# Split first-layer query products and re-spaced VectorE side work in a two-layer cross-attention kernel

## The chip, the cores and the metric

The kernel runs on one core of one Trainium2 chip. The metric is the device time of one execution in microseconds (us), from the first to the last instruction with what the launch adds around it; several runs are taken and their median counts.

## What is computed

Four sequences of 512 rows with 256 features pass through two layers. Cut to what matters here:

```python
# layer 0 (8 heads of 256), context of 1601 rows with 192 features
Q = x @ Wq;  K = ctx @ Wk;  V = ctx @ Wv          # per head
x = norm(softmax(Q @ K.T / 16) @ V @ Wo + x) * gamma + beta
# layer 1 (16 heads of 16)
x = attn(norm1(x), norm1(x)) @ o1 + x             # self-attention, 512 keys
x = attn(norm2(x), ctx) @ o2 + x                  # cross-attention, 1601 keys
x = geglu_ff(norm3(x)) + x                        # ff 1024
# each layer 1 weight is first rounded to 8 bits and back
```

## The kernel before

**Setup.** Layer 0 multiplies query and key weights ahead of time. For each pair of heads (`for r in range(4)`) TensorE forms the 256 x 192 product of the two weights per head (L844) and the product of value and output weights (L850). VectorE copies the first from PSUM to `abuf` (L1465, L1466, the last 64 columns twice), SyncE stores it in device memory (L440), and it copies the second to `wb` (L1468). Between these copies VectorE splits the first context (`split_context_low`) and reduces each layer 1 weight to its range (L1478); GpSimd turns the ranges into steps and rounds the weights. SyncE's queue is in order: the stores of r = 1 stand behind all loads of layer 1 weights.

**Layer 0.** A loop runs over four batches, and in each over eight heads. One head has 13 tiles of 128 keys. For each tile TensorE does five products for the scores (L934 to L938, operands of type float32r), ScalarE two exponentials (L1248, L1249), VectorE adds to `acc` (L1565) and subtracts to get the rounded-off part `pl` (L1567), and TensorE does five products with the keys two tiles later (`values`, L949 to L953). The projection of the next head (`q_project`, L903) is put behind the scores of tile 0: four products of the whole-precision `abuf` and `xT` of 512 columns each. VectorE splits its result (`split_head`, L1493 to L1501) behind tile 0. For tiles 3 to 10 the maxima of the next head are formed (L917, L918, VectorE L1507). At the end of a head VectorE takes the reciprocal of the sums (L1586) and scales the result (L1589 to L1597) before it turns to tile 0 of the next head. The values of tile 0 and of tile 1 need `pl` of that tile. Heads that begin and end a batch differ: the first has no reciprocal ahead of it, the last has no projection and no maxima in it.

**Between two batches** TensorE projects the context to the keys and values of layer 1 (L997 to L1005), ScalarE and VectorE split these (L1274, L1278, L1624, L1616), and then the output product (L1015) runs beside the projection (`first_project`, L861) and the maxima (L878, L879) of the next batch's first head.

**Layer 1.** It is one written-out order of 272 places, a place being one tile of 128 keys for a group of four heads: 64 places of self-attention (4 per unit), then 208 of cross-attention (13 per unit). In a place TensorE does four score products (L1189), among them the maxima products, "chunks", of a later unit (L1146), then the values of the tile before (L1173), then side work from a table `PLACE` (turns L1050, projections L1059 and L1070, outputs L1080 and L1092). Chunks go round three PSUM banks, so the fourth chunk of a place needs VectorE's maximum (L1785) of the first. All side products share one other bank. VectorE takes all maxima of a place and then does the side work (`side`): the rounded-off parts (`turned_low`, `rest`, `low`), the residual (`add_to_residual`, L1743), the gate (`cube`, `gated`), `hidden` (L1754), the norms in parts, the reciprocals. The norm is in four parts: statistics, start value, three Newton steps of three small instructions in one place (L1671 to L1673), and the result. At the end a tail of side products runs without attention beside it.

## Time and profile before

| what | value |
|---|---|
| median of three runs | 2859.2 us (2858.96 to 2868.27) |
| the profiled execution's own time | 2847.16 us |
| its span, first to last instruction | 2845.2 us |
| busy share PE, DVE, ACT, POOL | 90%, 75%, 46%, 10% |
| mean granted TensorE clock, share of full speed | 0.959 |

PE is TensorE, PEld its weight load, DVE VectorE, ACT ScalarE, POOL GpSimd, SPq the queue of SyncE. The spans 0 to 110 us are setup, 110 to about 1600 us layer 0, 1670 to 1990 us the self-attention places, 1990 to 2770 us the cross-attention places, and the rest the tail.

### The profile page before, as it was taken

The numbers are of one execution on the slowest core, as the hardware profiler recorded it, in microseconds if no ns is written. First come the engines' busy times: TensorE is split into PE (matmuls) and PEld (weight loads), VectorE is DVE, ScalarE is ACT, GpSimd is POOL, SyncE is SP. The second block draws the span as 40 slices with busy tenths as digits, with TensorE's granted clock in tenths as the row PEclk, the third lists the DMA queues.
The fourth block names the chain that finished last, engine by engine and source line by source line (L and its number), as shares of the span: only waits on it lengthen the run. The fifth ranks groups of instructions, "written<-read, shape, count | busy, mean of one in ns | idle before, by whom it ended". The sixth has DMA issues, their size and how long they took to land.

```text
span 2845.2 us, 36135 instructions
## 1 busy us (share of the span) xinstructions
PE 2565.1 (90%) x11964; PEld 1580.5 (56%) x11964; DVE 2128.4 (75%) x3882; ACT 1299.1 (46%) x2340; POOL 288.9 (10%) x168
## 2 busy tenths in 40 slices
PE   4699998999989999899999557888999999999988
PEld 3577876877767787677777412322222333333226
DVE  3798876888877888768887487788887776867743
ACT  0133333333342333523334145666677666766771
POOL 2695002000020000100000100000000000000000
PEclk7799999999999999999999778999999999999999
DMA  8000402001020010120000343352413122212101
GB/s 271 8 8 4 149 12 106 18 7 42 12 96 27 4 42 15 41 78 8 7 0 11 126 148 115 99 143 67 116 56 90 48 51 64 65 34 64 50 1 39
DMA packets 133512, 166.59 MB, mean 59 GB/s; under 512 B 40920, under 2 KB 102108, under 8 KB 133088
## 3 DMA queue, kind: packets, MB, share of 16 engines
q1 hardware_dynamic: 133376, 164.84, 19.0%
q8 instruction: 78, 1.28, 0.2%
q14 instruction: 58, 0.48, 0.1%
HBM read 104.51 MB, written 64.75 MB: 59 GB/s over the span
## 4 chain that ended last, share of the span: by engine, by line
PE 73%; DVE 19%; issue 3%; ACT 2%; SPq 1%; DMA 1%; DVEq 0%; POOL 0%; ACTq 0%; POOLq 0%
PE ps L1173 7%; PE ps L1146 6%; DVE nmp L1785 6%; PE ps L1189 5%; DVE nm L1785 3%; PE ps L949 3%; PE ps L903 3%; PE ps L934 3%; PE ps L938 3%; PE ps L950 3%; PE ps L936 3%; PE ps L951 3%; PE ps L935 3%; PE ps L937 3%; PE ps L953 3%; PE ps L952 3%
## 5 line engine op out<-in xcount | busy, mean ns | idle before, releaser
L1406 ACT ACTIVATE pe<-ps 128x512 f32<-128x512 f32 x1088 | 595.1, 603 | 354.9 <-PE ps L1189 352.9
L1248 ACT ACTIVATE pt<-ps 128x512 f32<-128x512 f32 x416 | 248.7, 598 | 874.0 <-PE ps L938 817.3
L1785 DVE TENSOR_REDUCE nmp<-ps 128x1 f32<-128x401 f32 x1024 | 510.6, 566 | 170.3 <-PE ps L1146 169.9
L1146 PE MATMUL ps<-ks,qs 96*128 96x401 bf16 (+1 forms) x1280 | 425.1, 357 | 88.7 <-DVE nm L1785 35.3
L1565 DVE TENSOR_TENSOR acc<-acc,pt 128x512 f32<-128x512 f32 x384 | 272.6, 710 | 209.1 <-ACT ph L1249 202.0
L1189 PE MATMUL ps<-qs,ks 104*128 104x512 bf16 x1088 | 414.2, 389 | 13.0 <-ACT pe L1406 10.7
L1146 PEld LDWEIGHTS ps<-ks,qs 96*128 96x128 bf16 x1280 | 125.7, 98 | 358.4 <-DVE nmp L1785 216.9
L1507 DVE TENSOR_REDUCE nmp<-ps 128x1 f32<-128x402 f32 x512 | 271.2, 567 | 26.3 <-PE ps L879 25.9
L1567 DVE TENSOR_TENSOR pl<-pt,ph 128x512 fp32r<-128x512 f32 x416 | 290.2, 698 | 0.0
L1249 ACT ACTIVATE ph<-ps 128x512 fp32r<-128x512 f32 x416 | 246.7, 593 | 0.0
L1189 PEld LDWEIGHTS ps<-qs,ks 104*128 104x128 bf16 x1088 | 105.1, 99 | 237.2 <-ACT pe L1406 138.5
L1173 PE MATMUL ps<-pe,vg 128*32 128x512 f32 x1664 | 224.7, 608 | 0.6 <-ACT pe L1406 0.5
L1785 DVE TENSOR_REDUCE nm<-ps 128x1 f32<-128x512 f32 x256 | 158.4, 681 | 48.1 <-PE ps L1146 47.8
L949 PE MATMUL ps<-ph,keyhl 128*128 128x512 f32 x416 | 180.9, 435 | 9.1 <-DVE pl L1567 9.1
L934 PE MATMUL ps<-qa_hi,cA_hi 128*128 128x512 f32 x416 | 176.3, 424 | 3.2 <-DVE qbm L1523 3.1
L950 PE MATMUL ps<-pl,keyhl 128*128 128x512 f32 x416 | 164.8, 396 | 0.0
L938 PE MATMUL ps<-qbm,cBm 67*128 67x512 f32 x416 | 164.7, 396 | 0.0
L951 PE MATMUL ps<-ph,keylo 128*128 128x512 f32 x416 | 164.3, 395 | 0.0
L936 PE MATMUL ps<-qa_hi,cA_lo 128*128 128x512 f32 x416 | 163.5, 393 | 0.0
L935 PE MATMUL ps<-qa_lo,cA_hi 128*128 128x512 f32 x416 | 163.3, 393 | 0.0
L937 PE MATMUL ps<-qb,cB 128*128 128x512 f32 x416 | 163.1, 392 | 0.0
L953 PE MATMUL ps<-pl,keyhl 128*128 128x512 f32 x416 | 162.9, 392 | 0.0
(227 smaller groups left out, 4010.8 us busy)
## 6 DMA issues: line engine op xcount, KB each, us to landing
ks<-stack_kx SPq DMA_DIRECT2D x64, 364.0 KB, 6.4
stack_kx<-stk SPq DMA_DIRECT2D x48, 416.0 KB
abuf<-scr_a SPq DMA_DIRECT2D x32, 256.0 KB, 2.6
ks<-stack_k SPq DMA_DIRECT2D x64, 112.0 KB, 3.8
vc<-values_x SPq DMA_DIRECT2D x16, 416.0 KB, 8.4
stack_q<-stg SPq DMA_DIRECT2D x48, 128.0 KB
stack_k<-stg SPq DMA_DIRECT2D x48, 128.0 KB
qs<-stack_q SPq DMA_DIRECT2D x16, 384.0 KB, 5.0
```

The source lines that it names most:

```text
L934: pe.matmul(o, cA_hi[:, key], qa_hi[p][:], start=True, stop=False)
L938: pe.matmul(o, cBm[:, key], qbm[p][0:DB + 3, :], start=False, stop=True).then_inc(s["qk_done"], 1)
L949: pe.matmul(bank(2), keyhl[:, k, 0:P], e[:], start=first, stop=False)
L950: pe.matmul(bank(2), keyhl[:, k, 0:P], f[:], start=False, stop=False)
L1146: pe.matmul(bank(CHUNK_BANKS[slot % CHUNK_DEPTH], kn), qs[0:MROW, u % QSLOTS, i, span(P * q, P)], keys(u, i, MROW, k0, kn), start=True, st ...
L1173: mm = pe.matmul(ps[span(32 * i, 32), VALUE_BANK, :], v, pe1[:, (tile + i) % 8, :], start=(k == 0), stop=(k == tiles_of(u) - 1))
L1189: pe.matmul(bank(SCORE_BANKS[n % SCORE_DEPTH]), keys(u, i, NSTK, P * k, P), qs[0:NSTK, u % QSLOTS, i, :], start=True, stop=True).then_inc( ...
L1406: sc.activation(pe1[:, n % 8, :], ps[:, SCORE_BANKS[n % SCORE_DEPTH], :], ACT.Exp) \
L1507: dve.tensor_reduce(nmp[:, i // 4, i % 4:i % 4 + 1], ps[:, 4 + (2 + i) % 4, 0:MC0], AX.X, ALU.max, negate=True).then_inc(s["w_free"], 1)
L1565: dve.tensor_tensor(acc[:], acc[:], pt[:, k % 2, :], ALU.add)
L1567: dve.tensor_tensor(pl[k % 3][:], pt[:, k % 2, :], ph[k % 3][:].bitcast(F32), ALU.subtract) \
L1785: dve.tensor_reduce(dst, ps[:, o, 0:m], AX.X, ALU.max, negate=True).then_inc(s["c_free"], 1)
```

## The change

Three things change together.

1. Layer 0 query projections. `abuf` holds two parts of the product of weights: the part rounded to float32r, written by ScalarE, and the rest, written by VectorE with a subtraction. `xT` is split the same way, once per batch. Each whole-precision product becomes three float32r products (high by high, high by low, low by high), 12 in place of 4 per head. The stored and loaded parts are twice as large. ScalarE's split of the first context is moved behind three rounds of the setup.
2. VectorE's side work in a place of layer 1 is cut in three: norm parts and reciprocals behind a quarter of the chunks, residual, gate and hidden behind half, and the rounded-off parts, `cube` and the norms' statistics at the end.
3. A norm has six parts, one Newton step in each of three places; the table of places moves later by up to two, or starts earlier, to fit.

```diff
-SELF_AT = {1: -12, 2: 2, 3: 14}
+SELF_AT = {1: -16, 2: 0, 3: 12}
-CROSS_AT = {0: 28, 1: 43, 2: 60, 3: 76}
+CROSS_AT = {0: 28, 1: 44, 2: 60, 3: 76}
-NORM_PARTS = 4
+NORM_PARTS = 6
-    for name, d in (("a.t0", 9), ("a.t1", 11), ("a.q0", 13), ("a.k0", 15), ("a.q1", 17), ("a.k1", 19),
-                    ("a.v0", 18), ("a.v1", 20)):
+    for name, d in (("a.t0", 13), ("a.t1", 15), ("a.q0", 17), ("a.k0", 19), ("a.q1", 21), ("a.k1", 23),
+                    ("a.v0", 22), ("a.v1", 24)):
...
-    for name, d in (("b.o0", 0), ("b.o1", 2), ("b.t0", 8), ("b.t1", 10), ("b.x0", 12), ("b.x1", 14)):
+    for name, d in (("b.o0", 0), ("b.o1", 2), ("b.t0", 9), ("b.t1", 11), ("b.x0", 13), ("b.x1", 15)):
...
-    for name, d in ([("c.o0", 0), ("c.o1", 2), ("c.t0", 7), ("c.t1", 9)] + [(f"c.g{c}", 11 + 2 * c) for c in range(FC)] +
-                    [(f"c.h{c}", 16 + 2 * c) for c in range(FC)] + [("c.y0", 33), ("c.y1", 36)]):
+    for name, d in ([("c.o0", 0), ("c.o1", 2), ("c.t0", 9), ("c.t1", 11)] + [(f"c.g{c}", 13 + 2 * c) for c in range(FC)] +
+                    [(f"c.h{c}", 18 + 2 * c) for c in range(FC)] + [("c.y0", 35), ("c.y1", 38)]):
...
-                sp.dma_start(abuf[h % 2][:], scr["a"][h]).then_inc(s[f"a_loaded{h % 2}"], 16)
+                sp.dma_start(abuf[h % 2][:].bitcast(F32), a_parts[h]).then_inc(s[f"a_loaded{h % 2}"], 16)
...
+            def project_rows(i, p):
+                for k in range(2):
+                    high, low = (abuf[p][:, k, part, span(P * i, P)] for part in range(2))
+                    pe.matmul(bank(4 + i), high, xT_hi[:, k, :], start=(k == 0), stop=False)
+                    pe.matmul(bank(4 + i), high, xT_lo[:, k, :], start=False, stop=False)
+                    mm = pe.matmul(bank(4 + i), low, xT_hi[:, k, :], start=False, stop=(k == 1))
+                return mm
...
+            def split_x_high(before):
+                sc.wait_ge(s["xt_loaded"], before * 16 + 16)
+                sc.activation(xT_hi[:], xT[:], ACT.Copy).then_inc(s["xt_hi"], 1)
+            for r in range(4):
+                if r == 3:
+                    split_x_high(0)
+                    sc.wait_ge(s["pads_ready"], 1)
+                    split_context_high(0, rawA0, rawB0)
+                for h in range(2):
...
+                    sc.activation(abuf[h][:, :, 0, 0:DL], a, ACT.Copy)
+                    sc.activation(abuf[h][:, :, 0, DL:D], a[:, :, P:DL], ACT.Copy).then_inc(s["a_hi"], 1)
...
+            def split_x_low(before):
+                dve.wait_ge(s["xt_hi"], before + 1)
+                dve.tensor_tensor(xT_lo[:], xT[:], xT_hi[:].bitcast(F32), ALU.subtract).then_inc(s["xt_lo"], 1)
...
                 for i in range(2):
                     dve.memset(stk[i][:, :, CHK[3][0] + CHK[3][1]:NKP], 0.0)
+                if not last:
+                    split_x_low(b + 1)
...
-                elif part == 2:
-                    for _ in range(3):
-                        then(dve.tensor_tensor(rt[:], ry[:], ry[:], ALU.mult))
-                        then(dve.tensor_tensor(rt[:], rt[:], hv[:], ALU.mult))
-                        then(dve.scalar_tensor_tensor(ry[:], rt[:], 1.5, ry[:], ALU.add, ALU.mult))
+                elif part < NORM_PARTS - 1:
+                    then(dve.tensor_tensor(rt[:], ry[:], ry[:], ALU.mult))
+                    then(dve.tensor_tensor(rt[:], rt[:], hv[:], ALU.mult))
+                    then(dve.scalar_tensor_tensor(ry[:], rt[:], 1.5, ry[:], ALU.add, ALU.mult))
...
-                    for v, n in CHUNKS_AT[now]:
+                    chunks = CHUNKS_AT[now]
+                    for m, (v, n) in enumerate(chunks):
+                        if m == len(chunks) // 4:
+                            side_early(now)
+                        if m == len(chunks) // 2:
+                            side_middle(now)
                         chunk_maximum1(v, n)
...
-                    side(now)
+                    if not chunks:
+                        side_early(now)
+                        side_middle(now)
+                    side_late(now)
```

## Rows read from the trace of the kernel before

**Rows 1.** The page, section 1: span and busy time by engine.
```profile
span 2845.2 us, 36135 instructions
PE 2565.1 (90%) x11964; PEld 1580.5 (56%) x11964; DVE 2128.4 (75%) x3882; ACT 1299.1 (46%) x2340; POOL 288.9 (10%) x168
```

**Rows 2.** Waits of TensorE, 1670 to 1990 us: total us, times, longest.
```profile
PE ps L1146 <- DVE nm L1785: 25.7, 25, 2.8
...
PE ps L1059 <- DVE xres L1743: 1.4, 2, 0.9
```

**Rows 3.** Waits of TensorE, 1990 to 2770 us.
```profile
PE ps L1146 <- DVE nmp L1785: 27.9, 31, 1.8
...
PE ps L1059 <- DVE act L1754: 6.1, 8, 0.8
```

**Rows 4.** Stretch view, 1670 to 1990: length, PE, PEld, DVE, ACT, POOL, clock, DMA.
```profile
1670.00:1990.00 320.00, 266.09 (x1316) 95.69 (x1314) 260.26 (x553) 198.64 (x348) 17.30 (x8) 0.93 0.36 104
```

**Rows 5.** Chain that ended last, 570 to 590 us: start, length, what.
```profile
574.53 3.44 PE ps L903 x8
...
578.20 0.24 PE ps L935
```

**Rows 6.** Timeline round one head's start, VectorE and TensorE: start, length.
```profile
572.25 3.36 DVE L1586 RECIPROCAL rec<-ps 128x512 f32<-128x512 f32 x1 [0.57 <-PE ps L960]
...
582.35 0.68 DVE L1567 TENSOR_TENSOR pl<-pt,ph 128x512 fp32r<-128x512 f32 x1
...
583.19 0.40 PE L949 MATMUL ps<-ph,keyhl 128*128 128x512 f32 x1
```

**Rows 7.** Timeline, other heads: one late, a batch's first, a batch's last.
```profile
247.03 0.87 DVE L1567 TENSOR_TENSOR pl<-pt,ph 128x512 fp32r<-128x512 f32 x1
...
247.95 0.50 PE L949 MATMUL ps<-ph,keyhl 128*128 128x512 f32 x1 [0.39 <-DVE pl L1567]
...
499.54 0.68 DVE L1567 TENSOR_TENSOR pl<-pt,ph 128x512 fp32r<-128x512 f32 x1
...
501.68 0.40 PE L949 MATMUL ps<-ph,keyhl 128*128 128x512 f32 x1
...
782.67 0.80 PE L949 MATMUL ps<-ph,keyhl 128*128 128x512 f32 x1 [1.75 <-DVE pl L1567]
```

**Rows 8.** Timeline between batches 1 and 2, VectorE and TensorE.
```profile
816.98 1.06 DVE L1624 TENSOR_TENSOR kr<-ps,stk 128x402 f32<-128x402 f32 x2
...
843.86 0.50 PE L878 MATMUL ps<-cA_hi,qa_hi 128*128 128x402 f32 x1 [2.86 <-DVE qbm L1501]
```

**Rows 9.** Groups by line: busy us, mean ns, idle before.
```profile
L1454 DVE TENSOR_TENSOR cA_lo<-rawA,cA_hi 128x1601 fp32r<-128x1601 f32 x4 | 7.3, 1826 | 5.8 <-ACT cA_hi L1230 5.8
L1406 ACT ACTIVATE pe<-ps 128x512 f32<-128x512 f32 x1088 | 595.1, 603 | 354.9 <-PE ps L1189 352.9
```

**Rows 10.** Stretch view of the setup, last column GB/s.
```profile
10.00:20.00 10.00, 8.84 (x39) 7.67 (x39) 2.47 (x5) 2.26 (x2) 2.26 (x1) 1.00 1.06 359
```
**Rows 11.** VectorE's timeline in the setup.
```profile
50.16 0.56 DVE L1465 COPY abuf<-ps 128x384 f32<-128x384 f32 x1 [25.22 <-DMA scr_a<-abuf]
...
65.39 0.96 DVE L1468 COPY wb<-ps 128x768 f32<-128x768 f32 x1 [0.61 <-PE ps L850]
...
92.21 0.69 DVE L1493 CAST qa_hi<-ps 128x512 fp32r<-128x512 f32 x1
```

**Rows 12.** Timeline, Newton steps of a third norm and the chunk behind.
```profile
2225.77 0.15 DVE L1671 TENSOR_TENSOR rt<-ry 128x4 f32<-128x4 f32 x1
...
2227.53 2.50 DVE L1785 TENSOR_REDUCE nmp<-ps 128x1 f32<-128x401 f32 x5
...
2228.17 0.34 PE L1146 MATMUL ps<-ks,qs 96*128 96x401 bf16 x1 [1.69 <-DVE nmp L1785]
```

**Rows 13.** Timeline, hidden part of the feed-forward and the product behind.
```profile
2281.66 0.74 DVE L1754 SCALAR_TENSOR_TENSOR act<-ps,ff1b,act 128x512 f32<-128x512 f32 x1
...
2282.46 0.50 PE L1059 MATMUL ps<-xhi,w 128*128 128x512 f32 x1 [0.77 <-DVE act L1754]
```

More of the change, by code:

```diff
@@ L255, in program @@
         ph = [place(f"ph{i}", [P, NQ], F32R, pt_at + 2048 * (2 + i)) for i in range(3)]
-        abuf = [place(f"abuf{p}", [P, 2, D], F32, pt_at + 12288 + 2048 * p) for p in range(2)]
+        region(4096)
+        abuf = [place(f"abuf{p}", [P, 2, 2, D], F32R, pt_at + 12288 + 4096 * p) for p in range(2)]
         rawA0 = place("rawA0", [P, NK], F32, pt_at)
@@ L853, in _ @@
             pe.wait_ge(s["ident_ready"], 1)
+            def project_rows(i, p):
[5 more added lines that the diff above has]
+                return mm
             def first_project(b):
[L857 removed]
+                pe.wait_ge(s["xt_lo"], b + 1)
                 pe.wait_ge(s["a_loaded0"], b * (4 * 16) + 16)
                 for i in range(2):
[L860 to L863 removed]
+                    project_rows(i, 0).then_inc(s["w_full"], 1)
             def first_chunk(b, i):
@@ L901, in q_project @@
                     for i in range(2):
-                        for k in range(2):
-                            mm = pe.matmul(bank(4 + i), abuf[p][:, k, span(P * i, P)], xT[:, k, :],
-                                           start=(k == 0), stop=(k == 1))
-                        mm.then_inc(s["w_full"], 1)
+                        project_rows(i, p).then_inc(s["w_full"], 1)
                 def max_chunk(j, h, i):
@@ L1610, in layer0_batch @@
                     dve.memset(stk[i][:, :, CHK[3][0] + CHK[3][1]:NKP], 0.0)
+                if not last:
+                    split_x_low(b + 1)
                 def low(n):
@@ L1827, in side @@
                         for st in "bc":
[L1828 to L1831 removed]
+                            if PLACE[b, st + ".o1"] + 1 + part == now and part:
                                 norm(b, st, part)
@@ L1835, in side, with side_middle, side_late @@
                         reciprocals(a)
+            def side_middle(now):
+                for key in SIDE:
+                    what = key[1][0:3]
+                    if PLACE[key] + 1 == now and what in ("b.o", "c.o"):
+                        add_to_residual(key)
+                    if PLACE[key] + 3 == now and what == "c.g":
+                        gated(key)
+                    if PLACE[key] + 1 == now and what == "c.h":
+                        hidden(key)
+                    if PLACE[key] + 2 == now and what == "c.y":
+                        add_to_residual(key)
+            def side_late(now):
+                for key in SIDE:
+                    what = key[1][0:3]
+                    if PLACE[key] + 1 == now and key in TURN_INDEX:
+                        turned_low(key)
+                    if PLACE[key] + 1 == now and key in SPLIT_INDEX:
+                        rest(key)
+                    if PLACE[key] + 1 == now and what == "c.g":
+                        cube(key)
+                for key in SPLITS:
+                    if PLACE[key] + 2 == now:
+                        low(key)
+                for b in range(NB):
+                    for st in "bc":
+                        if PLACE[b, st + ".o1"] + 1 == now:
+                            added((b, st + ".o0"))
+                            added((b, st + ".o1"))
+                            norm(b, st, 0)
             def unit(u):
```

52 lines of the change are left out of this document (16 added, 36 removed).

## Prediction

> **What bounds the kernel now.** I read the page first: in a span of 2845.2 us TensorE is busy 90% and VectorE 75% [rows 1]. So an average says TensorE; what a change is worth is decided by which of the two ends last at the place where it sits. Next the waits of TensorE by stage. In the self-attention places of layer 1 it waits 25.7 us for VectorE's maxima, in 25 waits [rows 2], in the cross-attention places 27.9 us in 31 waits, and 6.1 us for `hidden` [rows 3]. The stretch view of the self-attention places shows neither engine full: TensorE busy 266 of 320 us, VectorE 260, and a granted clock of 0.93 [rows 4]. There the two hold each other up in turn, and some of the time passes at the lower of the clock's two levels (1.2 of 2.4 GHz).
>
> For layer 0 the view that matters is the chain that ended last: it runs through TensorE alone, with the projection as one piece of 3.44 us [rows 5]. That looks like a direct gain. The timeline round the same piece says otherwise [rows 6]: VectorE works without a gap from the reciprocal at 572.25 to the end of the second `pl` at 583.03 (582.35 + 0.68), and TensorE's values of tile 1, which need that `pl`, start at 583.19. The chain shows TensorE, but VectorE is only a tenth of a microsecond behind it.
>
> **The projections, part by part.** Four whole-precision products take 3.44 us [rows 5], 0.86 each. A float32r product of 512 columns follows the one before after 0.23 us: the piece of L935 in the same view is 0.24, its neighbours 0.23. Twelve take 12 x 0.229 = 2.75 us, so TensorE has 0.69 us less to do per head. Where it goes:
>
> - Heads inside a batch, 6 x 4 = 24. TensorE comes to the values of tile 1 0.69 us earlier, but `pl` is ready no earlier: VectorE's row from the reciprocal to `pl` has no wait for the projection in it, and the reciprocal itself waits for the sums of the head before. In a head where TensorE does wait, it goes on 0.05 us after `pl` ends (247.03 + 0.87 = 247.90, and 247.95); in the steady head the gap is 0.16 us (583.03 to 583.19) [rows 6, 7]; so 0.11 us can be gained. Against it, the first product after a wait is recorded 0.50 us long where one that did not wait has 0.40 [rows 6, 7]: 0.1 us goes again. Gain 24 x 0 = 0, bounds 24 x -0.1 to 24 x 0.11: -2.4 to 2.6.
> - The first head of a batch has no reciprocal ahead. Its `pl` of tile 1 ends at 500.22 and the values start at 501.68 [rows 7]: 1.4 us of slack hold the whole 0.69. For three batches 3 x 0.69 = 2.1 us gained. The fourth, the very first head, runs at the lower clock, where 12 products at twice 0.229 (5.5) and 4 at twice 0.86 (6.9) compete with a slack I did not count: taken as nothing, bound 1.4.
> - The projection between batches stands ahead of a wait of 2.86 us for VectorE (L878) [rows 8]: nothing. Bound: the 0.69, three times.
> - The last head of each batch has no projection even now, and there TensorE waits 1.75 us for VectorE's `pl` [rows 7]. That is what all heads would look like with a projection of no length at all.
>
> The Trainium skill, "FP8 and Floating Point Precision", section "TensorE Precision Notes", says that true FP32 takes four passes through the array; by it three products of parts save a quarter, 0.86 us per head, and 28 x 0.86 = 24 us in all. The pieces of the chain give 0.69 and, as said, a path that does not pass it on.
>
> **What the split adds in layer 0.** `split_x_low` is a subtraction of 1024 columns, both inputs in SBUF. The same kind takes 1826 ns for 1601 columns, so 1024 x 1.14 = 1.17 us [rows 9]. It stands between the memset of the padding and `kr` at 816.98, which now follows the memset with no idle time of its own [rows 8]; TensorE's key products wait on `kr` (PSUM banks), ScalarE's evictions on those, and the split of the next context on them. So VectorE's chain between batches is 1.12 us longer (1.17 less the 0.05 by which two instructions overlap), three times: 3.4 us lost. Bounds 0 and 6. ScalarE's `split_x_high` (about 1 us, 1024 columns at 603 ns for 512 [rows 9]) lies beside VectorE's memset and subtraction; if that cover is gone, 3 us more.
>
> The Trainium skill, "SBUF — State Buffer", section "Who interferes with whom", says that a VectorE instruction with two SBUF inputs is shut out while GpSimd reads SBUF. By it the new subtraction could take several us. GpSimd's work between batches starts only when the last key product is out, later than the subtraction, so the sum leaves it out.
>
> **The setup.** VectorE's copies of r = 2 wait 25.22 us for the stores of r = 1 [rows 11]. These stand in SyncE's queue behind loads that run at 359 GB/s [rows 10]. The stores of r = 0 grow by 0.52 MB: 0.52 / 0.359 = 1.5 us later. The store itself grows by 0.26 MB: 0.7. ScalarE's rounding of 512 columns comes ahead of VectorE's subtraction, 0.6 by [rows 9], and `split_x_low` adds 1.2. Sum 4.0. VectorE's idle 0.61 ahead of the last copy to `wb` [rows 11] takes 0.6 of it: 3.4 us lost, as VectorE is busy from there through the ranges and GpSimd's steps to the first head at 92.21. Bounds: 1.2 (bytes hidden) and 7.
>
> Layer 0 and setup: 3.4 + 3.4 - 2.1 = 4.7 us slower.
>
> **VectorE's side work.** First what the three places don't do. TensorE's fourth chunk of a place needs the maximum of that place's first chunk. Between the first maximum of one place and that of the next stand the same instructions, in whatever order; so the wait for a maximum is not shortened by the order within a place. What helps is a place with less in it, or a result that comes sooner:
>
> - Newton steps. Nine small instructions take 1.76 us, from 2225.77 to the next maximum at 2227.53, and the fourth chunk waits 1.69 [rows 12]. With three in a place, 1.17 us leave it. Eleven norms have this in the loop. Three are like that row: 3 x 1.17; two more in the cross-attention places wait less, about the mean of 0.9 [rows 3], and I take half: 3.5 + 0.9 = 4.4 us. Six in self-attention: mean wait 25.7 / 25 = 1.0 [rows 2], where VectorE is nearly full and two thirds of it come back: 6 x 0.67 = 4.0.
> - `hidden`. It ends at 2282.40 and the next projection, which waits for the bank, starts at 2282.46 after 0.77 idle [rows 13]. Behind half the chunks it ends some 1.5 us sooner (three maxima of 0.5), more than the wait. 6.1 us in 8 waits [rows 3], and 0.1 for each restart: 6.9.
> - The residual in the middle: 1.4 [rows 2], with restarts 1.6.
> - Clock. 0.07 of 320 us [rows 4] is a deficit of 22 us; a tenth of it back: 2.1.
>
> Layer 1: 4.4 + 4.0 + 6.9 + 1.6 + 2.1 = 19.0 us faster. Bounds: nothing (all of it returns as other waits, and 4 us are lost), and 40, if half of the 25.7 and of the clock's deficit go besides (13 + 8). The later places of the table cost nothing: their users are two units away.
>
> **Sum.** 4.7 - 19.0 = -14.3 us. The profiled execution took 2847.16 us around a span of 2845.2; it becomes 2833. The median of the runs shown is 12 us above it; 2859.2 - 14.3 = 2845.
>
> **Rivals.**
>
> 1. The projection reaches the path. If VectorE is less late than the timeline shows, 24 x 0.69 = 17 us more come back: 2828. For it: the chain of the page passes L903 in each head. Against it: the last heads' waits. Chance 0.06. By the four passes that the Trainium skill counts (the same page on precision) it would be an estimate of 2845 - 24 + 2 = 2823.
> 2. Self-attention comes unstuck. Side work in the gaps lets the two engines hold each other less, and the clock stays up: 13 + 8 = 21 us more, 2824. For it: neither is full and the clock is 0.93. Against it: the argument on order. Chance 0.20.
> 3. Slower: chunk banks. With early work ahead of the second maximum, TensorE's next first chunk waits for it, ahead of its scores, and ScalarE's four exponentials (4 x 0.6) start late. It decides where early work exceeds what TensorE does between (values 1.0 and 0.4 of score and chunk, less one maximum of 0.6): from 0.8 us on. Parts of norms with 1.2 to 2.5 us stand in about 20 self-attention places: 20 x 1.2 = 24 us, and the 7.7 of gains there are gone: 2845 + 32 = 2877. For it: VectorE busy 260 of 320. Against it: where TensorE also has side work the gap is twice as wide. Chance 0.12.
> 4. Layer 1 gives nothing: each wait removed shows up as another, since VectorE's work is the same. Then only layer 0 is left: 2859 + 5 = 2864. Chance 0.14.
>
> The forecast has 0.48, and its own range is 2836 to 2856.
>
> **How the numbers follow.** A measurement tells 0.5% (14.3 us) from no change: below 2844.9 is faster, above 2873.5 slower. Of the forecast's 0.48 I give 0.20 to faster and 0.28 to the middle; rivals 1 and 2 are faster, rival 4 the same, rival 3 slower: 0.46, 0.42, 0.12. The range runs from rival 2 with 4 us of the unknown terms on its side (2820) to rival 4 with 2 us against it (2866); outside it are nearly all of rival 3, and the tails of 1, 2 and 4.
>
> **What would show it.** L903's place holds 336 float32r products 0.23 us apart and ends 0.7 us sooner; in all 24 heads TensorE waits 0.5 to 0.6 us for `pl` ahead of the values of tile 1, and a head's period stays within 0.1 of before. First heads have no such wait. The first head's split comes at about 96 in place of 92.21, and `kr` between batches 1.1 us after where the memset ends. In layer 1 the waits for `hidden` are gone, the 1.69 behind Newton steps is about 0.5, and the sum of waits for maxima falls by 6 to 10 us, no more. Wrong would be: the head's period 0.6 shorter (rival 1); 1670 to 1990 us shorter by over 15 (rival 2); first chunks waiting (rival 3).

## The result and the profile after

| what | before | after |
|---|---|---|
| median of three runs, us | 2859.2 | 2885.0 (2883.65 to 2886.07) |
| ratio | 1 | 1.010, 95% interval 1.0073 to 1.0128 |
| span of the profiled execution, us | 2845.2 | 2882.9 |
| mean granted TensorE clock | 0.959 | 0.953 |

The change made the kernel 25.8 us slower. The forecast was 14.3 us faster; of the rivals, only the third (slower, 2877) is near. The page of the changed kernel, which answers to [rows 1]:

```profile
span 2882.9 us, 36452 instructions
PE 2569.0 (89%) x12092; PEld 1609.2 (56%) x12092; DVE 2136.3 (74%) x3886; ACT 1309.5 (45%) x2360; POOL 294.0 (10%) x168
```

The span is 37.7 us longer and TensorE only 3.9 us busier: 34 us of it are idle time of TensorE. (The 37.7 are more than the 25.8 of the medians, because the profiled execution of the kernel before lies 12 us under its median.) To place the loss I cut the traces at the same events: the first product of the row maxima (L1155 before, L1161 after) of units 0, 16 and 31, the bounds of self-attention and cross-attention. Before, they start at 1668.04, 1990.15 and 2737.48 us; after, at 1676.08, 2023.71 and 2773.86. The stretch view of the two stages (length, busy time of PE, PEld, DVE, ACT, POOL, granted clock, DMA share, GB/s), changed kernel first:

```profile
1676.08:2023.71 347.63, 278.35 (x1321) 99.83 (x1321) 262.23 (x553) 201.38 (x350) 17.93 (x8) 0.88 0.34 98
2023.71:2773.86 750.15, 700.31 (x3770) 237.48 (x3770) 577.68 (x1238) 509.42 (x917) 34.95 (x24) 1.00 0.22 61
```

and the kernel before, cut in the same way:

```profile
1668.04:1990.15 322.11, 267.10 (x1320) 96.16 (x1320) 260.41 (x553) 200.13 (x349) 17.30 (x8) 0.92 0.36 106
1990.15:2737.48 747.33, 701.80 (x3769) 239.07 (x3769) 577.45 (x1238) 508.89 (x917) 34.39 (x24) 0.99 0.22 61
```

Up to layer 1 the changed kernel is 8.0 us late, in self-attention it loses 25.5 more, in cross-attention 2.8. TensorE's 1,320 products of self-attention take 11 us more of busy time at a granted clock of 0.88 in place of 0.92, and the waits grow. The waits of TensorE in self-attention (1676 to 2024 us), which answer to [rows 2]:

```profile
PE ps L1152 <- DVE nm L1817: 25.0, 32, 2.7
PE ps L1076 <- DVE sr L1755: 8.3, 2, 5.2
PE ps L1161 <- DVE nm L1817: 6.8, 11, 1.4
```

and in cross-attention (2024 to 2774 us), to [rows 3]:

```profile
PE ps L1152 <- DVE nmp L1817: 37.3, 48, 1.8
```

L1152 is the chunk (L1146 before), L1161 the row maxima (L1155 before), L1076 the projection of values (L1070 before), which waits until `rest` has read the one side bank. The kernel before had, for the last two:

```profile
PE ps L1070 <- DVE sr L1725: 4.0, 2, 2.0
PE ps L1155 <- DVE nm L1785: 1.0, 5, 0.2
```

Taken over all projections and outputs, the waits for `sr` in self-attention are 22.9 us after the change and 13.8 before. The waits for `hidden` (6.1 us in [rows 3]) are gone, but those for maxima rose from 27.9 to 37.3 us where the prediction had them fall.

The head of layer 0, VectorE and TensorE, which answers to [rows 6]. First VectorE:

```profile
575.85 3.36 DVE L1617 RECIPROCAL rec<-ps 128x512 f32<-128x512 f32 x1 [0.57 <-PE ps L966]
...
585.95 0.68 DVE L1598 TENSOR_TENSOR pl<-pt,ph 128x512 fp32r<-128x512 f32 x1
```

then TensorE in the same head, the end of the scores of tile 3, the chunks, and the values of tile 1:

```profile
585.07 0.39 PE L944 MATMUL ps<-qbm,cBm 67*128 67x512 f32 x1
585.48 0.45 PE L923 MATMUL ps<-cA_hi,qa_hi 128*128 128x402 f32 x1
585.77 0.35 PE L924 MATMUL ps<-cBm,qmm 65*128 65x402 f32 x1
...
586.68 0.50 PE L955 MATMUL ps<-ph,keyhl 128*128 128x512 f32 x1 [0.19 <-DVE pl L1598]
```

`pl` still ends 10.8 us after the reciprocal begins (586.63), and the values start 0.05 behind it, at 10.83 after the reciprocal where it was 10.94. The time that TensorE has less to do is now spent in a gap ahead of the chunks (0.41 from start to start, where two products stand 0.23 apart) and in the wait of 0.19.

### The profile page after: what moved, and what is told of

Read it like the earlier page. It is cut to its first block, busy times and chain, and to the rows that moved or that the text cites. A ratio compares the mean times of both kernels' runs of the same rounds, so it can differ in the third digit from the quotient of the medians.

```text
span 2882.9 us, 36452 instructions
## 1 busy us (share of the span) xinstructions
PE 2569.0 (89%) x12092; PEld 1609.2 (56%) x12092; DVE 2136.3 (74%) x3886; ACT 1309.5 (45%) x2360; POOL 294.0 (10%) x168
## 3 DMA queue, kind: packets, MB, share of 16 engines
q1 hardware_dynamic: 133376, 175.32, 19.8%
## 4 chain that ended last, share of the span: by engine, by line
PE 63%; DVE 25%; issue 5%; ACT 3%; DMA 2%; SPq 2%; DVEq 0%; POOL 0%; ACTq 0%; POOLq 0%
PE ps L1179 8%; PE ps L1152 6%; DVE nmp L1817 5%; PE ps L1195 5%; DVE rec L1617 4%; PE ps L955 3%; DVE nm L1817 3%; PE ps L956 3%; PE ps L957 3%; PE ps L1065 3%; PE ps L959 3%; PE ps L958 3%; PE ps L923 3%; PE ps L924 3%; PE ps L940 3%
## 5 line engine op out<-in xcount | busy, mean ns | idle before, releaser
L1152 PE MATMUL ps<-ks,qs 96*128 96x401 bf16 (+1 forms) x1280 | 427.8, 359 | 101.3 <-DVE nmp L1817 42.1
L1152 PEld LDWEIGHTS ps<-ks,qs 96*128 96x128 bf16 x1280 | 126.0, 98 | 386.1 <-DVE nmp L1817 239.4
L1538 DVE TENSOR_REDUCE nmp<-ps 128x1 f32<-128x402 f32 x512 | 271.8, 569 | 24.7 <-PE ps L888 24.1
L955 PE MATMUL ps<-ph,keyhl 128*128 128x512 f32 x416 | 184.2, 443 | 15.0 <-DVE pl L1598 15.0
L940 PE MATMUL ps<-qa_hi,cA_hi 128*128 128x512 f32 x416 | 165.4, 398 | 3.2 <-DVE qbm L1554 3.1
L958 PE MATMUL ps<-ph,keyhl 128*128 128x512 f32 x416 | 163.3, 393 | 0.0
```

Of the source, the lines that this page charges most:

```text
L940: pe.matmul(o, cA_hi[:, key], qa_hi[p][:], start=True, stop=False)
L955: pe.matmul(bank(2), keyhl[:, k, 0:P], e[:], start=first, stop=False)
L1152: pe.matmul(bank(CHUNK_BANKS[slot % CHUNK_DEPTH], kn), qs[0:MROW, u % QSLOTS, i, span(P * q, P)], keys(u, i, MROW, k0, kn), start=True, st ...
L1538: dve.tensor_reduce(nmp[:, i // 4, i % 4:i % 4 + 1], ps[:, 4 + (2 + i) % 4, 0:MC0], AX.X, ALU.max, negate=True).then_inc(s["w_free"], 1)
```

## The experiments

Each kernel was timed in five rounds against the kernel before on the same chip, whose median was 2855.75 to 2857.88. Fifteen kernels ran, in four sets. Stage lengths come from one profiled execution each. Two tables, of medians and of stage lengths, gather the ones that matter most at the end of this section.

### Which part loses

Four kernels, each the kernel before with one part of the change. The layer 0 part alone (`project_rows`, the splits, `a_parts`; layer 1 untouched):

> The kernel before with the layer 0 part of the change alone: query projections as three products of parts, and the splits they need; layer 1 as before. In the trace of the changed kernel layer 1 begins 8.0 us later than in the trace of before. Both theories say: 5 to 8 us slower than before (3.8 in the setup, 3 to 4 between batches, the heads at 40.76 us each as before). If instead it is 0 or faster, the projection reached the path and all of the loss is in layer 1.

Measured: 8.3 us slower, ratio 1.0028 (1.001 to 1.0047).

The three places alone:

```diff
-                    side(now)
+                        if m == len(chunks) // 4:
+                            side_early(now)
+                        if m == len(chunks) // 2:
+                            side_middle(now)
...
+                    side_late(now)
```

> The kernel before with VectorE's side work of layer 1 in three places alone; four norm parts and the old table. Theory A (the order costs: work ahead of the later maxima of a place delays them, and the rounded-off parts at the very end keep the one side bank longer): 12 to 25 us slower than before, lost in self-attention. Theory B (the table and the six norm parts cost, by new collisions in a place): 5 to 9 us faster than before, by the hidden waits that go.

Measured: 24.7 us slower, ratio 1.0090 (1.0068 to 1.0111), as theory A said.

The table and the six norm parts alone (`NORM_PARTS = 6`, one Newton step per part, the later `PLACE`):

> The kernel before with six norm parts and the later table alone; side work in its old order behind all maxima of a place. Theory A: 0 to 6 us faster (the 1.69 us waits behind Newton steps shrink, nothing else changes). Theory B: 12 to 25 us slower, lost in self-attention.

Measured: 3.8 us faster, ratio 0.9988 (0.9973 to 1.0004). Theory B falls. The trace shows where its gain stops. In three cross-attention units the period falls by 3.8 (51.24 to 47.47 us, for one), more than the 1.17 us per norm that I had. The two units behind each of them get 1.8 and 1.1 us longer with the later table, and self-attention is 328.5 us long in place of 322.1. The three parts add up to 8.3 + 24.7 - 3.8 = 29.2 us, near what the whole change costs.

The three places in cross-attention only:

```diff
+                        if now >= 64 and m == len(chunks) // 4:
+                            side_early(now)
+                        if now >= 64 and m == len(chunks) // 2:
+                            side_middle(now)
...
+                    if not (now >= 64):
+                        side(now)
+                        continue
```

> The three places in the 208 cross-attention places alone; the 64 self-attention places keep the old order; four norm parts, old table. Both theories: 5 to 9 us faster (the waits for hidden go, 6.1 us and their restarts). If theory A holds in cross-attention too, the gain is under 3 us; set against the order in all places, the difference is the price of the order in self-attention: 20 us or more by A, nothing by B.

Measured: 7.7 us slower, ratio 1.0023 (1.0008 to 1.0039). The forecast of both theories missed, and theory A holds in cross-attention too: that stage is 755.2 us long in place of 747.3 although the waits for `hidden` are gone, as TensorE's waits for maxima rise from 27.9 to 35.6 us. The rest of the order's 24.7 lies in self-attention (17 by the medians; in the trace of the three places that stage is 345.7 us long).

### Which of the three places

The norm parts and the reciprocals early, nothing else:

```diff
+                        if m == len(chunks) // 4:
+                            side_early(now)
...
-                    side(now)
+                    side_middle(now)
+                    side_late(now)
```

> The kernel before with the norm parts and reciprocals alone moved behind a quarter of a place's maxima; everything else behind all maxima as before. The order alone made it 24.7 us slower (2880.95 against 2856.27). Theory A1 (work ahead of the second maximum delays the maxima of the place, and the next place's first chunks wait for their banks): 18 to 28 us slower, as much as the whole order. Theory A2 (the rounded-off parts at the end hold the side bank): 0 to 8 us slower.

Measured: 33.3 us slower, ratio 1.0124 (1.0102 to 1.0147), more than either theory said.

Residual, gate and `hidden` in the middle, nothing else:

```diff
+                        if m == len(chunks) // 2:
+                            side_middle(now)
...
-                    side(now)
+                    side_late(now)
+                    side_early(now)
```

> The kernel before with residual, gate and hidden alone behind half of the maxima; the rest behind all maxima, rounded-off parts first, as before. A1 and A2: the waits for hidden (6.1 us and 8 restarts) and for the residual (1.4 us) go, and no norm part is ahead of a maximum: 6 to 9 us faster. If moving anything ahead of a maximum costs what it saves, 2 us either way.

Measured: 11.6 us faster, ratio 0.9953 (0.9936 to 0.9969), more than forecast; the trace is 3.6 us shorter in self-attention and 8.1 in cross-attention.

All behind the maxima, in the change's sequence:

```diff
-                    side(now)
+                    side_early(now)
+                    side_middle(now)
+                    side_late(now)
```

> All side work behind all maxima of a place, but in the order of the change: norm parts, then residual, gate and hidden, then the rounded-off parts. Nothing delays a maximum within its place; only the rounded-off parts come later. A1: 0 to 6 us slower. A2: 12 to 25 us slower.

Measured: 14.5 us slower, ratio 1.0054 (1.0036 to 1.0071). So A1 and A2 are both true, each chiefly in its own stage. With the block behind all maxima, self-attention is already 344.6 us long, nearly as long as with the early place (345.6): there the loss is that the rounded-off parts come behind the norm parts. TensorE's waits for `sr` in that stage show it: 13.8 us in the kernel before and in the one with the middle alone, 22.7 with the block and 23.0 with the early place. Cross-attention is 750.8 with the block and 763.5 with the early place: there the loss is that the norm parts come ahead of maxima (waits for maxima 27.3 and 34.2 us). The sizes are less sure than the causes: the block's trace is 6 us above its kernel's median, which is only 14.5 us above before, and with the early place the waits of the row maxima in self-attention grow too (L1155: 5.0 us, 0.6 with the block, 1.0 before).

One place of self-attention shows the first mechanism. The kernel with the block, unit 2, VectorE and TensorE:

```profile
1699.86 1.37 DVE L1676 TENSOR_SCALAR xres<-xres,mv,ry 128x256 f32<-128x256 f32 x4
1701.27 0.75 DVE L1725 SCALAR_TENSOR_TENSOR sr<-ps,fold,stg 128x512 f32<-128x512 f32 x1
1702.08 0.80 PE L1059 MATMUL ps<-xhi,wk 128*128 128x512 f32 x1 [2.48 <-DVE sr L1725]
1702.67 0.63 PE L1059 MATMUL ps<-xlo,wk 128*128 128x512 f32 x1
1703.10 0.63 PE L1059 MATMUL ps<-xhi,wk 128*128 128x512 f32 x1
```

and the same place before:

```profile
1695.65 0.74 DVE L1725 SCALAR_TENSOR_TENSOR sr<-ps,fold,stg 128x512 f32<-128x512 f32 x1
...
1696.44 0.50 PE L1059 MATMUL ps<-xhi,wk 128*128 128x512 f32 x1 [1.06 <-DVE sr L1725]
1696.78 0.39 PE L1059 MATMUL ps<-xlo,wk 128*128 128x512 f32 x1
1697.01 0.40 PE L1059 MATMUL ps<-xhi,wk 128*128 128x512 f32 x1
```

The result part of a norm (1.37 us) now stands ahead of `sr`; the projection waits for the bank 2.48 us where it waited 1.06, 1.42 more. Behind the wait the products follow each other after 0.43 us, before after 0.23: TensorE came out of the longer wait at the lower clock (granted clock 1.00 up to 1701.7 us, 0.50 from there to 1708.4). The whole unit in the stretch view, with the block:

```profile
1689.71:1716.41 26.70, 19.45 (x81) 7.62 (x82) 20.00 (x47) 12.06 (x23) 0.00 (x0) 0.81 0.16 47
```

and before:

```profile
1685.49:1706.08 20.59, 15.07 (x81) 5.99 (x81) 19.45 (x47) 13.13 (x25) 0.00 (x0) 1.00 0.20 59
```

6.1 us longer: 2.9 are the two bank waits of the unit (2.48 and 2.87 in place of 1.06 and 1.36), and TensorE's same 81 products take 4.4 us more busy time with the clock at 0.81; a wait of 1.0 for a maximum at the unit's end is gone. Over the whole stage with the block, PE is busy 283.1 us where it was 267.1, at a granted clock of 0.87 in place of 0.92: in this execution 16 of the 22.5 us lost are longer busy time of the same products. The Trainium skill, "TensorE: Matmul & The Clock Gate", section "HAM oscillation — how this bites in real kernels", describes a loop in which a wait in every round, there for DMA, sends TensorE back to the slow level each time. This trace agrees, here with waits for VectorE: 0.81 against 1.00 for one unit.

### A version that beats both, and one that looked as if it would

Six parts and the later table, with the middle place and the norm parts last:

> Six norm parts and the later table (3.8 us faster alone), with residual, gate and hidden in the middle of a place, the norm parts behind all maxima. If the two gains add up and only the early norm parts cost: 9 to 13 us faster than before, the best version so far. If not: like the table alone, 2 to 5 us faster.

Measured: 14.2 us faster, ratio 0.9959 (0.9942 to 0.9975); the gains nearly add up (3.8 + 11.6 = 15.4).

The same with six parts and the later table for the feed-forward's norms only:

```diff
-NORM_PARTS = 4
+NORM_PARTS, C_PARTS = 4, 6
-... [("c.o0", 0), ("c.o1", 2), ("c.t0", 7), ("c.t1", 9)] ...
+... [("c.o0", 0), ("c.o1", 2), ("c.t0", 9), ("c.t1", 11)] ...
```

> Residual, gate and hidden in the middle of a place (11.6 us faster alone), and six norm parts with the later table for the three norms of the feed-forward alone; the self-attention places keep four parts and the old table. In the traces the six parts took 3.8 us out of each of three cross-attention units (51.2 to 47.4) and the later table put 1 to 2 us back into each of the units behind, while the self-attention places became 6 to 9 us longer. If this is right: self-attention 318 to 319 us long as with the middle alone, and 13 to 20 us faster than before, the best version. If the longer self-attention places were chance: like the version with six parts everywhere, 14 us faster.

Measured: 2839.6 us, 16.1 us faster, ratio 0.9940 (0.9921 to 0.9960), the fastest that does all of the computation. Its reason is only half borne out. Cross-attention is 734.4 us long, but self-attention is 329.6 in this profile and not 318.6, though its program is the same there as in the version with the middle alone: with this program that stage varied by 11 us between two executions. With the old order of side work it varied less, and there the table does cost: 321.0 to 324.0 us in the six traces with the old table, 328.5 and 328.7 in the two with the new one. It is open whether this version is faster than the one with six parts everywhere: the intervals of the two overlap.

The rounded-off parts moved ahead instead, to the middle:

```diff
                         if m == len(chunks) // 2:
                             side_middle(now)
+                            side_late(now)
```

> As the version with residual, gate and hidden in the middle (11.6 us faster than before), with the rounded-off parts and cube moved to the middle too; norm parts behind all maxima; four parts, old table. The side bank comes free up to two maxima sooner, and the maxima behind are later by the length of the parts. If in self-attention the side bank is what ends last: self-attention 310 to 316 us long (318.6 without), 14 to 20 us faster than before. If the maxima are: self-attention 322 to 335 us long, 0 to 10 us slower than without.

Measured: 32.2 us slower, ratio 1.0121 (1.0099 to 1.0142), far more than either branch of the forecast. Self-attention is 323.3 us long; the loss is in cross-attention, 777.3 where the middle alone has 739.3. The side bank comes free sooner, and TensorE's waits for `sr` fall from 13.8 to 3.3 us, but its waits for the maxima of chunks rise from 26.0 to 36.0: self-attention gains nothing (318.6 with the middle alone). In cross-attention `cube`, `turned_low` and the norms' statistics ahead of maxima cost 38 us; new there are 8.0 us in which the row maxima wait for VectorE.

### What sets a head of layer 0

Only the high by high products:

```diff
-                    pe.matmul(bank(4 + i), high, xT_hi[:, k, :], start=(k == 0), stop=False)
-                    pe.matmul(bank(4 + i), high, xT_lo[:, k, :], start=False, stop=False)
-                    mm = pe.matmul(bank(4 + i), low, xT_hi[:, k, :], start=False, stop=(k == 1))
+                    mm = pe.matmul(bank(4 + i), high, xT_hi[:, k, :], start=(k == 0), stop=(k == 1))
```

> The layer 0 part of the change alone with the products high by high only: 4 float32r products per head in place of 12, so the parts' other products are left out of the computation. TensorE has 1.8 us less per head than with 12 and 2.5 us less than the kernel before. VectorE's chain sets the head: period stays 40.76 us (0.1 less at most), and the kernel is 4 to 9 us slower than before, like the layer 0 part alone. Rival, TensorE's work sets the head: 24 x 1.8 = 44 us faster than the layer 0 part alone, 36 us faster than before.

Measured: 10.6 us slower than before, ratio 1.0036 (1.0019 to 1.0053), a little more than forecast. With 8 products less per head not a microsecond came back. Two heads of it (the starts of the reciprocal), and where TensorE's time went:

```profile
996.09 3.36 DVE L1615 RECIPROCAL rec<-ps 128x512 f32<-128x512 f32 x1 [0.57 <-PE ps L964]
1036.85 3.36 DVE L1615 RECIPROCAL rec<-ps 128x512 f32<-128x512 f32 x1 [0.57 <-PE ps L964]
...
1043.83 0.49 PE L953 MATMUL ps<-ph,keyhl 128*128 128x512 f32 x1 [1.47 <-DVE pl L1596]
1047.68 0.50 PE L953 MATMUL ps<-ph,keyhl 128*128 128x512 f32 x1 [0.19 <-DVE pl L1596]
```

1036.85 - 996.09 = 40.76, the period of before; TensorE waits for `pl` instead.

VectorE's chain shortened, TensorE's work as before:

```diff
-                    dve.reciprocal(rec[:], ps[:, 7, :]).then_inc(s["rec_done"], 1)
+                    dve.reciprocal(rec[:, 0:NQ // 2], ps[:, 7, 0:NQ // 2]).then_inc(s["rec_done"], 1)
```

> The kernel before with the reciprocal of layer 0 taken over 256 of its 512 columns (the other half of the rows is left unscaled): VectorE has 1.7 us less at the start of each head, whole-precision projection as before. If VectorE's chain sets the head by 0.05 to 0.16 us, TensorE is the bound at once: period 40.5 to 40.7 us, 2 to 8 us faster than before, and the last heads 1.7 shorter (another 5). If VectorE alone sets it by much: period 39.1, 40 us faster.

Measured: 19.8 us faster, ratio 0.9937 (0.9917 to 0.9957); the forecast of 2 to 8 missed. The loop heads stay at 40.76; what gets shorter is chiefly the last head of each batch, which has no projection in it (33.5 or 35.1 before, 32.1 now), and the stretches behind it.

```profile
978.36 1.76 DVE L1586 RECIPROCAL rec<-ps 128x256 f32<-128x256 f32 x1 [0.57 <-PE ps L960]
1019.12 1.76 DVE L1586 RECIPROCAL rec<-ps 128x256 f32<-128x256 f32 x1 [0.57 <-PE ps L960]
```

So neither engine alone sets the head. Both at once (the layer 0 part of the change and the short reciprocal):

> The layer 0 part of the change together with the reciprocal over 256 of 512 columns (half of the rows left unscaled). Theory: TensorE's work and VectorE's chain each take 40.76 us per head, so shortening one alone gives nothing in the loop heads; with both, the head is bound by TensorE with the shorter projection, 40.76 - 0.69 = 40.07 us (40.0 to 40.2), and the kernel is 24 x 0.69 = 16.6 us less the 8 us that the splits cost, 5 to 12 us faster than with the short reciprocal alone (2835.9), and 25 to 32 us faster than before. Rival, something else holds the head at 40.76: period unchanged, 5 to 8 us slower than with the short reciprocal alone.

Measured: 2826.8 us, 30.8 us faster than before, ratio 0.9894 (0.9876 to 0.9913), and 9.2 us faster than with the short reciprocal alone.

```profile
975.13 1.76 DVE L1617 RECIPROCAL rec<-ps 128x256 f32<-128x256 f32 x1 [0.57 <-PE ps L966]
1015.14 1.76 DVE L1617 RECIPROCAL rec<-ps 128x256 f32<-128x256 f32 x1 [0.57 <-PE ps L966]
```

A head now takes 40.01 us: the projection's gain, 0.75 us per head, is there as soon as VectorE's chain no longer holds it. TensorE's work and VectorE's chain both took 40.76 us, within the 0.1 us by which single heads differ.

### The changed kernel mended, one stage and then both

The changed kernel with the old order in its 64 self-attention places (the edit `now >= 64` as above):

> The changed kernel with the order of before in its 64 self-attention places (rounded-off parts first, norm parts last, all behind the maxima); three places in the cross-attention places, six parts, new table and layer 0 as changed. If the self-attention loss is this order: self-attention 327 to 330 us long (347.6 changed, 328 with the table alone), 17 to 22 us faster than the changed kernel, so 2863 to 2868, 5 to 12 us slower than before. If it is not: 2880 or more.

Measured: 2869.7 us, ratio to before 1.0040 (1.0021 to 1.0060), 15.3 us faster than the changed kernel, just short of the forecast; self-attention 328.7 us where it was 347.6.

The changed kernel with its norm parts last in every place:

```diff
-                        if m == len(chunks) // 4:
-                            side_early(now)
...
                     side_late(now)
+                    side_early(now)
```

> The changed kernel with the norm parts and reciprocals put last in every place, all else as changed. The parts add up if it is the layer 0 part (8 us slower) on top of six parts with the middle (14 us faster): 2848 to 2854, 4 to 10 us faster than before and 30 to 36 us faster than the changed kernel.

Measured: 2853.5 us, ratio 0.9985 (0.9971 to 0.9998), 31.5 us faster than the changed kernel and 16.2 faster than the one above; cross-attention 734.7 us where that one has 755.7. Those two differ in cross-attention only by the place of the norm parts, and TensorE's waits for maxima there are 38.4 and 24.5 us. (The changed kernel was timed beside a median of 2859.2, the mended ones beside 2857.6: set against its own median, the changed kernel is 1.6 us less slow, and 31.5 becomes 29.9.) A place with a Newton step in it, norm parts early (VectorE, then TensorE's fifth chunk, which needs the second maximum):

```profile
2670.45 0.58 DVE L1817 TENSOR_REDUCE nmp<-ps 128x1 f32<-128x401 f32 x1 [0.48 <-PE ps L1152]
...
2670.76 0.88 POOL L801 COPY vg<-vc 128x832 f32<-128x832 f32 x1 [32.66 <-DMA vc<-values_x]
...
2670.94 0.72 DVE L1703 TENSOR_TENSOR rt<-ry 128x4 f32<-128x4 f32 x1
2671.69 0.16 DVE L1704 TENSOR_TENSOR rt<-rt,hv 128x4 f32<-128x4 f32 x1
2671.88 0.16 DVE L1705 SCALAR_TENSOR_TENSOR ry<-rt,ry 128x4 f32<-128x4 f32 x1
2672.08 2.02 DVE L1817 TENSOR_REDUCE nmp<-ps 128x1 f32<-128x401 f32 x4
...
2672.71 0.34 PE L1152 MATMUL ps<-ks,qs 96*128 96x401 bf16 x1 [1.07 <-DVE nmp L1817]
```

and last (TensorE's fourth chunk, which needs the first maximum; its fifth goes on without a wait):

```profile
2656.80 0.15 DVE L1703 TENSOR_TENSOR rt<-ry 128x4 f32<-128x4 f32 x1
2656.99 0.16 DVE L1704 TENSOR_TENSOR rt<-rt,hv 128x4 f32<-128x4 f32 x1
2657.18 0.16 DVE L1705 SCALAR_TENSOR_TENSOR ry<-rt,ry 128x4 f32<-128x4 f32 x1
2657.43 2.99 DVE L1817 TENSOR_REDUCE nmp<-ps 128x1 f32<-128x401 f32 x6
...
2658.06 0.34 PE L1152 MATMUL ps<-ks,qs 96*128 96x401 bf16 x1 [0.17 <-DVE nmp L1817]
```

Ahead of the first maximum VectorE has an idle time of 0.48 us, while TensorE does the last place's values and the first chunk isn't there yet. Side work at the end of a place lies in that time (last: no idle time, a wait of 0.17). Side work behind the first maximum leaves it empty and delays the second maximum instead (early: 0.48 idle, a wait of 1.07). Not all of the 1.07 is the order's: the first small instruction took 0.72 us where it takes 0.15 elsewhere, beside GpSimd's copy of 0.88. Without a copy beside it the same step costs 0.51. The three Newton steps of one norm in the changed kernel, early:

```profile
2264.05 0.34 PE L1152 MATMUL ps<-ks,qs 96*128 96x401 bf16 x1 [0.51 <-DVE nmp L1817]
2267.54 0.34 PE L1152 MATMUL ps<-ks,qs 96*128 96x401 bf16 x1 [0.51 <-DVE nmp L1817]
2271.12 0.34 PE L1152 MATMUL ps<-ks,qs 96*128 96x401 bf16 x1 [0.51 <-DVE nmp L1817]
```

and in the kernel with the table alone, where they are last in their places; the second of the three has no wait behind it:

```profile
2238.33 0.34 PE L1146 MATMUL ps<-ks,qs 96*128 96x401 bf16 x1 [0.51 <-DVE nmp L1784]
2244.43 0.34 PE L1146 MATMUL ps<-ks,qs 96*128 96x401 bf16 x1 [0.18 <-DVE nmp L1784]
```

### The runs in two tables

| kernel | median us | ratio to before, 95% |
|---|---|---|
| layer 0 part alone | 2864.6 | 1.0010 to 1.0047 |
| three places alone | 2881.0 | 1.0068 to 1.0111 |
| table and six parts alone | 2852.4 | 0.9973 to 1.0004 |
| early place alone | 2891.2 | 1.0102 to 1.0147 |
| middle place alone | 2846.3 | 0.9936 to 0.9969 |
| one block, norms first | 2872.4 | 1.0036 to 1.0071 |
| feed-forward six parts, middle | 2839.6 | 0.9921 to 0.9960 |
| changed, norms last | 2853.5 | 0.9971 to 0.9998 |

| stage of the trace, us | before | changed | table alone | middle | block | early | changed, norms last |
|---|---|---|---|---|---|---|---|
| start of layer 1 | 1668.0 | 1676.1 | 1674.8 | 1665.3 | 1672.2 | 1664.6 | 1680.8 |
| self-attention | 322.1 | 347.6 | 328.5 | 318.6 | 344.6 | 345.6 | 328.4 |
| cross-attention | 747.3 | 750.2 | 742.3 | 739.3 | 750.8 | 763.5 | 734.7 |

The start of layer 1 lies between 1664.6 and 1674.8 in the ten traces that have layer 0 as before, and between 1676.1 and 1682.7 in the four with twelve products and the whole reciprocal; single differences of a few microseconds there say nothing. The traces whose program in a stage is that of before spread less: 321.0 to 324.0 us in self-attention (six), 746.9 to 750.0 in cross-attention (five). The differences on which the argument rests are larger than that.

## Why the prediction was wrong, step by step

**The step that failed** is the one on which layer 1 rested: "Between the first maximum of one place and that of the next stand the same instructions, in whatever order; so the wait for a maximum is not shortened by the order within a place." The same instructions stand there, but not in the same time. Two things that the step left out decide. VectorE waits for the first chunk of a place (0.48 us in the rows above), and only work at the end of a place fills that time. And a projection waits for `rest` or `turned_low` by name, and not for "the side work": with 1.37 us of a norm ahead of it, the wait grew by 1.42. The mended kernels show the price directly: some 30 us between the changed kernel and the same kernel with norms last. With self-attention alone mended 15.3 come back; the other 16.2 lie in cross-attention (stage lengths 755.7 and 734.7), as self-attention is equally long in both mended kernels (328.7 and 328.4).

**Rival 3** named the early work ahead of the second maximum, the loss of 24 us and 2877. The size is near (2885), the place half right. It put all of it into self-attention as waits of a place's first chunk. The runs put that mechanism into cross-attention, at the later chunks of the same place. In self-attention it is chiefly the side bank waits (22.9 in place of 13.8 us) and the clock, which no part of the prediction named, and besides the waits of the row maxima (6.8 in place of 1.0); the waits of chunks grow least (29.8 in place of 28.1). A chance of 0.12 was too low for it: the trace of before had the bank waits (1.06 and 1.36 in the unit shown), and I read only the waits for maxima.

**Clock.** The term gave back 2.1 us. In self-attention it took: TensorE's busy time rose by 11 us over the same products, with the clock 0.88 in place of 0.92. Its sign followed the waits, as in the block's unit.

**Newton steps.** The 1.69 of [rows 12] became 0.51, as foreseen, but in the changed kernel three times over, 1.53 in all: the term counted the 1.17 that leave one place and not that they arrive in two others. With the steps last in their places (0.51, none and 0.18) the gain is real, and in the whole unit larger than 1.17: 3.8 us with the table alone. But "the later places of the table cost nothing" failed: 1.8 and 1.1 us in the two units behind. Net in cross-attention 5.0 (747.3 to 742.3), near the 4.4. The 4.0 of self-attention came with the other sign: about 6 us longer (328.5 and 328.7 in the two traces with the new table and the old order, 321.0 to 324.0 in the six with neither changed).

**`hidden` and the residual.** 6.9 + 1.6 = 8.5 predicted, 11.6 measured with the middle place alone. Right in mechanism: the 6.1 us of waits for `hidden` and the 1.4 for the residual are gone from its trace.

**Layer 0.** Heads of the loop: 24 x 0 predicted, and the period is 40.76 in both. The account behind it held but for one size: a tenth of a microsecond earlier, a tenth lost with the restart, and the gain appears when VectorE's chain is shorter. The wait was to be 0.5 to 0.6 and is 0.19 for `pl`, the rest ahead of the chunks (0.18 and 0.11) and in the restart. The last sentence on this term, that a head with no projection waits 1.75, was the best witness. The four passes that the Trainium skill counts ("FP8 and Floating Point Precision", section "TensorE Precision Notes") would make a gain of 0.86 per head where nothing hides it, an estimate from its passes and the 3.44 us of the rows; the head that lets it through shows 0.75, between that and the 0.69 from rows.

The setup: 3.4 predicted, 3.8 measured at the first head's split. VectorE, which answers to [rows 11]:

```profile
52.67 0.56 DVE L1494 TENSOR_TENSOR abuf<-ps,abuf 128x384 fp32r<-128x384 f32 x1 [27.25 <-ACT abuf L1256]
...
95.98 0.69 DVE L1524 CAST qa_hi<-ps 128x512 fp32r<-128x512 f32 x1
```

Between batches, which answers to [rows 8]:

```profile
820.36 0.24 DVE L1641 MEMSET stk<- 128x93 uint32 x2
820.62 1.23 DVE L1485 TENSOR_TENSOR xT_lo<-xT,xT_hi 128x1024 fp32r<-128x1024 f32 x1
821.76 1.05 DVE L1657 TENSOR_TENSOR kr<-ps,stk 128x402 f32<-128x402 f32 x2
```

The new subtraction takes 1.23 (1.17 predicted) and moves `kr` by 1.14. No GpSimd instruction ran beside it, as foreseen, and it was not shut out. The shut-out by GpSimd ("SBUF — State Buffer", section "Who interferes with whom", of the Trainium skill) shows 6 us later, in both kernels alike: beside GpSimd's instruction of 5.7 us (from 826.21 in the changed kernel) a subtraction with two SBUF inputs (L1649) takes 4.03 us, where its neighbours take 0.56.

The sum of layer 0 was 4.7, and the part alone cost 8.3. To see where it lies, set the four traces with twelve products and the whole reciprocal against the ten with layer 0 as before. The first reciprocal starts at 152.0 to 154.6 us in place of 150.0 to 152.4, so about 2 of the setup's 3.8 arrive there. The three stretches from a batch's last reciprocal to the first of the next sum to 287.2 to 290.5 in place of 285.3 to 287.0, about 3 longer, where 3.4 - 2.1 = 1.3 was forecast: the gain of the first heads is not to be seen. The last heads, which the prediction left out of the sum as they have no projection, take 35.0 to 35.2 us in all 16 cases, where with the old projection they take 33.5 in some batches and 35.1 in others: about 4 us per execution. Why they do is open. The 8.0 us between the two traces at the start of layer 1 hold one thing more that is not the change's: a head of the first batch that takes 42.5 us in some traces of either kind and 46.1 in others (42.46 before, 46.15 after).

**In all**: 4.7 - 19.0 was predicted. With the norm parts last the changed kernel is 4.1 us faster than before (2853.5 against 2857.6): 8.3 lost in layer 0, so 12.4 gained in layer 1, where 19.0 was predicted. The early place of the norm parts costs 31.5 by the medians. That gives 27.4 slower, and 25.8 against the 2859.2 that the kernel before took beside the changed one.

## What to carry to other kernels

Two engines that hand banks to and fro are not served by moving work "into the gaps" of one: ask for each piece who waits for it by name, put what releases a bank first among the side work (not ahead of the maxima, which release banks too: there it cost 32 us), and leave what nobody waits for (here norm parts) at the point where the engine would be idle anyway. A gain on an engine that the chain shows alone is worth nothing while the other chain is as long to a tenth of a microsecond; shorten each alone, then both. Where waits already bring the granted clock down, price a wait with its clock: here 2.9 us of longer waits came with 4.4 us of slower products.

## What was not expected of the hardware

- Two waits of 2.5 and 2.9 us in one unit, together 2.9 us longer than before, cost more behind them than in them: the products behind followed each other after 0.43 us, not 0.23, TensorE's busy time in the unit grew by 4.4 us, and its granted clock was 0.81 where it was 1.00.
- Two chains of one head, on two engines, were equal to within what the traces show: 40.76 with either one shortened (by 2.5 us on TensorE, 1.6 on VectorE), 40.01 with both.
- The same program needed 318.6 us in one profiled execution and 329.6 in another for the 64 self-attention places, where another order of the same work needed 321.0 to 324.0 in six.
